# An edge network's first layer on two halves of the array, with ScalarE adding the bias

**Profiler page.** The page is one execution under the profiler, slowest core; times in us unless marked ns, Lnnn a source line. Parts: engine busy times, 40 slices in busy tenths (PEclk is TensorE's granted clock), DMA queues, the critical chain, the costliest instruction groups (busy, mean ns, idle before and its releaser), DMA issues.

```text
span 2527.2 us, 38948 instructions
## 1 busy us (share of the span) xinstructions
PE 2294.2 (91%) x12104; PEld 1900.0 (75%) x12104; DVE 2097.0 (83%) x4152; ACT 1618.1 (64%) x3112; POOL 1685.1 (67%) x1679
## 2 busy tenths in 40 slices
PE   4898999989999999989999999998999999999997
PEld 4777787878777777777777777777777777777776
DVE  7787888888888888888888888888888888888886
ACT  7566666666666666666666666666666666666664
POOL 7666666666666666666666666666666666666663
PEclk8999999999999999999999999999999999999998
DMA  9444444444444444444444444444444444444441
GB/s 312 129 130 128 135 145 131 139 129 146 132 135 134 131 141 140 134 132 138 142 135 131 143 135 137 133 138 137 138 132 138 135 141 133 138 133 136 141 138 57
DMA packets 136360, 349.31 MB, mean 138 GB/s; under 512 B 32018, under 2 KB 58324, under 8 KB 136148
## 3 DMA queue, kind: packets, MB, share of 16 engines
q0 software_dynamic: 77376, 211.39, 28.8%
q1 hardware_dynamic: 58772, 135.37, 16.1%
HBM read 333.82 MB, written 12.82 MB: 137 GB/s over the span
## 4 chain that ended last, share of the span: by engine, by line
DVE 33%; PE 28%; issue 16%; another core or an unknown queue 12%; ACT 9%; POOL 1%; DVEq 1%; DMA 0%; ACTq 0%; SPq 0%
DVE bank L694 11%; PE bank L856 9%; DVE mhl L704 9%; DVE oh L683 5%; PE bank L872 5%; DVE rlo L430 4%; ACT bank L602 3%; PE bank L852 2%; PE bank L854 2%; PE bank L850 2%; PE bank L828 2%; PE bank L829 2%; ACT mhl L609 2%; DVE hl L676 2%
## 5 line engine op out<-in xcount | busy, mean ns | idle before, releaser
L585 POOL DMA_INDIRECT hx<-gather_table,sidx x1612 | 1646.6, 1021 | 795.3 <-issue 395.5
L856 PE MATMUL bank<-wc,hf 128*128 128x256 f32 x3224 | 969.3, 381 | 22.8 <-issue 22.3
L694 DVE SCALAR_TENSOR_TENSOR bank<-bank,gt,hx 128x256 f32<-128x256 f32 x1612 | 681.2, 483 | 274.3 <-remote 160.4
L850 PE MATMUL bank<-wcr,hh 128*128 128x256 f32 x1612 | 706.0, 438 | 6.1 <-issue 5.4
L602 ACT COPY bank<-c 128x512 f32<-128x512 f32 x802 | 445.2, 588 | 207.6 <-DVE mhl L704 150.3
L595 ACT ACTIVATE hh<-bank 128x512 fp32r<-128x512 f32 x403 | 239.6, 595 | 522.8 <-remote 477.9
L704 DVE SCALAR_TENSOR_TENSOR mhl<-bank,mhl 128x512 fp32r<-128x512 f32 x806 | 516.1, 681 | 37.6 <-ACT mhl L609 24.0
L609 ACT ACTIVATE mhl<-bank 128x512 fp32r<-128x512 f32 x806 | 465.3, 603 | 114.2 <-DVE bank L694 78.1
L856 PEld LDWEIGHTS bank<-wc,hf 128*128 128x128 f32 x3224 | 497.8, 189 | 39.9 <-issue 38.8
L872 PE MATMUL bank<-mhl,oh 128*128 128x512 f32 x1612 | 456.8, 405 | 31.1 <-DVE mhl L704 24.6
L852 PE MATMUL bank<-wcr,hh 128*128 128x256 f32 x1612 | 454.7, 282 | 11.3 <-issue 10.3
(11 more groups left out here) (103 smaller groups left out, 1235.2 us busy)
## 6 DMA issues: line engine op xcount, KB each, us to landing
raw<-in_attr_m SPq DMA_DIRECT2D x202, 512.0 KB
hx<-gather_table,sidx POOLq DMA_INDIRECT x1612
x_sba<-in_x SPq DMA_DIRECT2D x12, 512.0 KB, 8.8
gather_table<-x_sba SPq DMA_DIRECT2D x12, 512.0 KB, 7.7
xt<-in_x SPq DMA_DIRECT2D x48, 128.0 KB
out<-xt SPq DMA_DIRECT2D x48, 128.0 KB
dst_i<-in_dst_m SPq DMA_DIRECT2D x1, 805.5 KB
sidx<-in_src_m SPq DMA_DIRECT2D x1, 805.5 KB
```

The source lines that it names most:

```text
L585: eng.indirect_dma_start(out=hx[:, u % NX, j, :], out_offset=None, in_=tables, in_offset=bass.IndirectOffsetOnAxis(ap=sidx[:, t:t + 1], ax ...
L694: last = eng.scalar_tensor_tensor(out=b, in0=b, scalar=gt[:, t:t + 1], in1=hx[:, u % NX, 2 * q + j, :], op0=ALU.mult, op1=ALU.add)
L850: eng.matmul(o, hh[:, u % 2, e0:e0 + P], wcr[:, 0, :], start=False, stop=False, skip_group_check=seeded)
L856: last = eng.matmul(o, hf[:, u % 2, e0:e0 + P], wc[:, 1, :], start=False, stop=(j == 1), skip_group_check=seeded)
```

**Old kernel.**

- median of 3 runs: 2531.38 us (2527.84 to 2531.51)
- profiled execution: 2528.9 us, span 2527.2 us
- PE (matrix products): 2294.2 us, 91%
- PEld (weight loads): 1900.0 us, 75%
- DVE (VectorE): 2097.0 us, 83%
- ACT (ScalarE): 1618.1 us, 64%
- POOL (GpSimd): 1685.1 us, 67%
- mean granted TensorE clock: 0.988 of full
- chain that ended last: DVE 33%, PE 28%, issue 16%, unknown queue 12%, ACT 9%

**Computes.**

```python
# 6,250 nodes of width D = 256, 206,250 edges sorted by dst, F = 64 edge features, float32
h = relu(layernorm(x))                           # gather table
polarity = clip(edge_attr[:, 0:1], 0, 1)
raw = edge_attr[:, 1:]                           # (E, 64)
e = relu(raw @ W_e1.T + b_e1) @ W_e2.T + b_e2    # 64 -> 256 -> 256
edge_emb = (e * (polarity + 0.01)) @ W_le.T + b_le
msg = relu(h[src] + edge_emb)
aggr = segment_sum(msg, dst)
u = (h + aggr) @ W_g1.T + b_g1
out = x + relu(layernorm(u) * ln_g + ln_b) @ W_g2.T + b_g2
```

**Patch.** The 512 edges of a unit are put as two times 256: edges 0 to 255 in partitions 0 to 63, edges 256 to 511 in partitions 64 to 127, each loaded once. Weights and raw values are rounded with a remainder each; per feature half there are three products (high with high, low weights with high values, high weights with low values), each as two matmuls of 64 rows and 256 columns, one for each edge half, in two PSUM banks. A bank now holds both feature halves of one edge half. ScalarE adds the bias while it takes the values out, and writes the first feature half twice: rounded (`hh`) and plain (`h0`); VectorE takes the remainder from these two in SBUF.

```diff
-        bank = [ctx.enter_context(nc.psum_tensor(f"bank{i}", [P, 512], F32)) for i in range(8)]
+        pair = ctx.enter_context(nc.psum_tensor("pair", [P, 2, 512], F32))
+        bank = [pair[:, 0, :], pair[:, 1, :]]
+        bank += [ctx.enter_context(nc.psum_tensor(f"bank{i}", [P, 512], F32)) for i in range(2, 8)]
...
-        raw = sb("raw", [P, NR, 1024], F32, early)
-        rhi = sb("rhi", [P, NM, 512], F32R, early)
-        rlo = sb("rlo", [P, NM, 512], F32R, early)
+        raw = sb("raw", [P, NR, 512], F32, early)
+        rhi = sb("rhi", [P, NM, 256], F32R, early)
+        rlo = sb("rlo", [P, NM, 256], F32R, early)
...
-            eng.tensor_tensor(rlo[F:P, u % NM, :], part(u)[F:P], rhi[F:P, u % NM, :].bitcast(F32),
+            eng.tensor_tensor(rlo[:, u % NM, :], part(u), rhi[:, u % NM, :].bitcast(F32),
                               ALU.subtract).then_inc(r_rl, 1)
...
+                def feature(k):
+                    return pair[:, :, D * k:D * k + D]
+
+                def halves(tile):
+                    return tile.rearrange("p (h n) -> p h n", h=2)
...
                     def hidden_high(u):
                         if u >= 2:
                             eng.wait_ge(r_l2, 2 * (u - 2) + 2)
-                        eng.wait_ge(r_l1, 2 * u + 1)
-                        eng.activation(hh[:, u % 2, :], LA[0][:, :], ACT.Relu).then_inc(r_hh, 1)
-                        eng.wait_ge(r_l1, 2 * u + 2)
-                        eng.activation(hf[:, u % 2, :], LA[1][:, :], ACT.Relu).then_inc(r_hf, 1)
+                        eng.wait_ge(r_l1, u + 1)
+                        eng.activation(halves(hh[:, u % 2, :]), feature(0), ACT.Relu, bias=b1[:, 0:1]).then_inc(r_hh, 1)
+                        eng.activation(halves(h0[:, u % 2, :]), feature(0), ACT.Relu, bias=b1[:, 0:1]).then_inc(r_h0, 1)
+                        eng.activation(halves(hf[:, u % 2, :]), feature(1), ACT.Relu, bias=b1[:, 1:2]).then_inc(r_hf, 1)
...
                         eng.wait_ge(r_hh, u + 1)
-                        eng.scalar_tensor_tensor(out=hl[:, u % 2, :], in0=LA[0][:, :], scalar=0.0,
-                                                 in1=hh[:, u % 2, :].bitcast(F32),
-                                                 op0=ALU.max, op1=ALU.subtract).then_inc(r_hl, 1)
+                        eng.wait_ge(r_h0, u + 1)
+                        eng.tensor_tensor(hl[:, u % 2, :], h0[:, u % 2, :], hh[:, u % 2, :].bitcast(F32),
+                                          ALU.subtract).then_inc(r_hl, 1)
...
                     def first_layer(u):
                         eng.wait_ge(r_rl, u + 1)
                         if u == 0:
-                            eng.wait_ge(r_one, 1)
                             eng.wait_ge(s_wt, 1)
+                        if u >= 1:
+                            eng.wait_ge(r_hf, u)
                         for k in range(2):
-                            if u >= 1:
-                                eng.wait_ge(r_hf if k else r_hl, u)
-                            eng.matmul(LA[k][:, :], w1r[:, 0, k * P:k * P + P], rhi[:, u % NM, :], start=True, stop=False)
-                            eng.matmul(LA[k][:, :], w1r[:, 1, k * P:k * P + P], rlo[:, u % NM, :],
-                                       start=False, stop=True).then_inc(r_l1, 1)
+                            for i, (w, r) in enumerate(((0, rhi), (1, rhi), (0, rlo))):
+                                for h in range(2):
+                                    last = eng.matmul(LA[h][:, D * k:D * k + D], w1r[F * h:F * h + F, w, k * P:k * P + P],
+                                                      r[F * h:F * h + F, u % NM, :], start=(i == 0), stop=(i == 2))
+                        last.then_inc(r_l1, 1)
```

More of the change, by code:

```diff
@@ L48, with gnn @@
 NODE_GROUPS = [(4 * g, min(4, NT - 4 * g)) for g in range((NT + 3) // 4)]
-def gnn(nc, x, src, dst, src_m, dst_m, pol_m, pol, first, attrT, attr_m, W_e1T, b_e1, b_e1r, W_e2, b_e2, W_leT, b_le,
+def gnn(nc, x, src, dst, src_m, dst_m, pol_m, pol, first, attrT, attr_m, W_e1T, b_e1, W_e2, b_e2, W_leT, b_le,
         W_g1T, b_g1, ln_g, ln_b, W_g2T, b_g2, out):
@@ L97, in setup @@
             wle = sb("wle", [P, 2, D], F32, c)
-            btmp = sb("btmp", [P, D], F32, c)
-            btmr = sb("btmr", [P, D], F32R, c)
             bg1 = sb("bg1", [1, D], F32, c)
@@ L120, in setup @@
                 (w1[0:F, :], W_e1T), (w1[F:P, :], W_e1T),
-                (btmp[0:1, :], b_e1r[None, :]), (btmp[32:33, :], b_e1r[None, :]),
                 (b1[:, :], b_e1),
@@ L155, in gpsimd @@
                 eng.memset(g2r[:, :].bitcast(F32), 0.0).then_inc(s_m, 1)
-                eng.memset(w1r[:, 1, :].bitcast(F32), 0.0).then_inc(s_m, 1)
                 eng.iota(iota_i[:, :], pattern=[[1, P]], base=0, channel_multiplier=0).then_inc(s_io, 1)
@@ L159, in gpsimd @@
                 eng.wait_ge(s_z, 3)
-                eng.wait_ge(s_m, 6)
+                eng.wait_ge(s_m, 5)
                 eng.wait_ge(s_io, 2)
@@ L190, in vector @@
                 eng.wait_ge(s_w, 16 * len(loads))
[L191 to L195, removed]
+                eng.wait_ge(s_m, 5)
+                link(eng, eng.tensor_copy(w1r[:, 0, :], w1[:, :]))
                 yield
-                eng.tensor_tensor(w1r[F:P, 0, :], w1[F:P, :], w1r[F:P, 1, :].bitcast(F32), ALU.subtract)
-                eng.tensor_tensor(w1r[32:33, 1, :], btmp[32:33, :], btmr[32:33, :].bitcast(F32),
-                                  ALU.subtract).then_inc(s_wt, 1)
+                eng.tensor_tensor(w1r[:, 1, :], w1[:, :], w1r[:, 0, :].bitcast(F32), ALU.subtract).then_inc(s_wt, 1)
                 yield
@@ L401, in gnn @@
         r_load = [sem(f"r_load{i}") for i in range(NR)]
-        r_one = sem("r_one")
         r_rh = sem("r_rh")
@@ L407, in gnn @@
         early = ExitStack()
-        raw = sb("raw", [P, NR, 1024], F32, early)
-        rhi = sb("rhi", [P, NM, 512], F32R, early)
-        rlo = sb("rlo", [P, NM, 512], F32R, early)
+        raw = sb("raw", [P, NR, 512], F32, early)
+        rhi = sb("rhi", [P, NM, 256], F32R, early)
+        rlo = sb("rlo", [P, NM, 256], F32R, early)
         def part(u):
-            return raw[:, (u // 2) % NR, 512 * (u % 2):512 * (u % 2) + 512]
+            return raw[:, (u // 2) % NR, 256 * (u % 2):256 * (u % 2) + 256]
         def loaded(eng, u):
@@ L423, in raw_high @@
             if u >= NM:
-                eng.wait_ge(r_l1, 2 * (u - NM) + 2)
+                eng.wait_ge(r_l1, u - NM + 1)
             eng.copy(rhi[:, u % NM, :], part(u)).then_inc(r_rh, 1)
@@ L478, in edge_path @@
                 hf = sb("hf", [P, 2, 512], F32, c)
+                h0 = sb("h0", [P, 2, 512], F32, c)
                 oh = sb("oh", [P, 3, 4, P], F32R, c)
@@ L488, in edge_path @@
                 r_hf = sem("r_hf", c)
+                r_h0 = sem("r_h0", c)
                 r_hl = sem("r_hl", c)
@@ L640, in _ @@
                     eng.wait_ge(s_o1, 16 * FIRST)
+                    eng.wait_ge(a["s_w"], a["n_w"])
                     hidden_high(0)
@@ L749, in finish @@
                                           ALU.add).then_inc(n_y, 1)
-                    eng.memset(rlo[0:F, :, :].bitcast(F32), 1.0).then_inc(r_one, 1)
                     own = a["vector"](eng)
@@ L1234 @@
     tiles = (E + 1023) // 1024
-    attr_m = _np.zeros((tiles, P, 1024), _np.float32)
     wide = _np.zeros((F, tiles * 1024), _np.float32)
     wide[:, :E] = w["edge_attr_65"][:, 1:].T
-    attr_m[:, 0:F, :] = wide.reshape(F, tiles, 1024).transpose(1, 0, 2)
-    attr_m[:, F:P, :] = attr_m[:, 0:F, :]
+    attr_m = _np.ascontiguousarray(wide.reshape(F, tiles, 2, 2, 256).transpose(1, 3, 0, 2, 4)).reshape(tiles, P, 512)
     data = [
@@ L1245 @@
         ("attrT", _np.ascontiguousarray(w["edge_attr_65"].T)), ("attr_m", attr_m),
-        ("W_e1T", _np.ascontiguousarray(w[p + "W_e1"].T)), ("b_e1", w[p + "b_e1"].reshape(2, P).T), ("b_e1r", w[p + "b_e1"]),
+        ("W_e1T", _np.ascontiguousarray(w[p + "W_e1"].T)), ("b_e1", w[p + "b_e1"].reshape(2, P).T),
         ("W_e2", w[p + "W_e2"]), ("b_e2", w[p + "b_e2"].reshape(2, P).T),
```

**Forecast.** The prediction took TensorE's stream as the first bound and VectorE's cycle as the second. About 40 us from TensorE and about 40 us of waits, off the kernel before, gave 2450 us, range 2395 to 2590.

**Outcome.** The edit cost 3.0% of the run time.

| | before | with the change |
|---|---|---|
| median | 2530.49 us (10 runs, 2527.37 to 2533.59) | 2608.63 us (9 runs, 2588.37 to 2627.34) |
| ratio | | 1.0296, 95% interval 1.0263 to 1.0329 |

The kernel became slower by about 78 us, outside the predicted range. Later, on two other chips, where the kernel before took 2565.47 and 2574.99 us, the ratio was 1.0161 (1.0125 to 1.0196) and 1.023 (1.0201 to 1.026): slower everywhere, by an amount that depends on the chip.

A forecast was written before the change was run, and what follows sets the result against it.

The forecast's parts named there:

- 0.20 us less per unit, 81 us in all: TensorE's first layer: six overlapping pairs take 0.72 us per unit where four long steps took 0.92.
- about 40 us from TensorE: TensorE's share of the forecast gain, after part of the 81 us is lost to emptying the array.
- A part of that: Switching TensorE between whole and half rows: some of at most 0.32 us per unit (129 us) comes back.
- a shorter stream of TensorE is a shorter kernel: Whole loop: the sum goes by TensorE first, about 93% busy mid-run, and by VectorE's cycle second.
- VectorE's saving: VectorE's raw-value remainder falls from 512 to 256 elements per partition: 0.2 us per unit, 80 us off VectorE.
- about 40 us of waits: Gaps shrink as VectorE no longer reads the bank TensorE waits for: about 40 us of the forecast gain.
- The gap of 0.77 us before a transposition: An idle stretch in the unit's chain, named among gaps that should shrink; no separate size given.
- ScalarE's second pass would be hidden: First feature half: about 160 us more ScalarE work, still near 70% busy; values 0.6 us later, about a unit of lead.
- The stated way to a slower kernel: TensorE's halves don't overlap: twelve steps take 1.44 us, 210 us more, about 2620 us; chance of slower overall 0.22.

**Why the prediction was wrong.**

**The main cause.** Per unit of 512 edges the first layer became twelve short products on half the array's rows instead of four long ones on all rows. On one chip, with every other part of the change in place, going back to four whole-row products (whose sums mix the two edge halves) took the kernel from 2629.5 to 2564.75 us, 0.9967 of the kernel before; this one part makes the whole loss and more. On another chip the same step back gave 0.9975.

**The step that failed: "0.20 us less per unit, 81 us in all", and "about 40 us from TensorE".** The forecast was that twelve half-row products run as six overlapping pairs, 0.72 us per unit instead of 0.92, and that a part of at most 0.32 us comes back because the array has to empty between whole and half rows. The mechanism was right as far as it went. The halves overlap (starts of a pair a few ns apart, pairs about 0.115 us apart), and emptying the array costs about what was bounded: as medians over the run the steps were 0.308 us into the first pair where the last pass before it alone takes 0.215, 0.224 us between the first two pairs and 0.209 us from the last pair to the segment sum, each where 0.115 would be the pair's own; together about 0.30 us. "A part of that" was the mis-sized term: nearly all of it comes back. From the last start of the second layer to the segment sum TensorE's stream takes 1.22 us where it took 1.15, 0.07 us or 28 us per run more instead of 40 us less. The Trainium skill, TensorEngine Tiling (Array Packing), Key Properties, says that changing the tiling mode drains TensorE and that different tiles load and multiply in parallel; the trace agrees with both, at 0.30 us for a change there and back.

**The premise beneath it: that a shorter stream of TensorE is a shorter kernel.** Eight half-row products instead of twelve (the product with the low weights left out) took 0.24 us per unit or 97 us per run out of that stretch, and on the same chip the kernel became only 8 us shorter (2605.68 to 2597.95 us; the kernel before took 2565.47). TensorE waited elsewhere, 124.8 us instead of 52.2 for VectorE's messages before the segment sum, and its granted clock (the mean over a run, as a share of full) was 0.956 instead of 0.982. At the lower of its two levels, 1.2 GHz, products of 256 columns started 0.21 to 0.22 us apart instead of 0.12, so the clock alone may have cost up to 59 us of the 97 (an estimate from these figures, for the case that TensorE sets the pace). In the kernel with four whole-row products TensorE waits 86.1 us for VectorE's messages and 79.3 us for ScalarE's last pass over the banks. The work goes round between TensorE, ScalarE and VectorE; most of what is saved on TensorE turns up as waits or as a lower clock. A longer stretch does count: 1.80 us of it, with tiny products added, cost 143 us against the four-product variant, for a stream longer by 0.65 us per unit or 260 us (at a lower clock too, 0.965 against 0.983).

**What no term had: TensorE held back, and its clock.** On one chip twelve half-row products are 65 us slower than four whole-row ones by the medians, at median granted clocks of 0.975 and 0.983; at nearly equal clocks (one execution each, 0.981 and 0.982) they are 42 us slower. Of that 28 us are the longer stretch. Some 14 us are left there; of the 23 us between the two figures up to 17 can be put down to the lower clock of the other runs (an estimate as above). In the traces of these two executions TensorE is held back far more often with the change: steps of over 0.65 us between products that wait for no semaphore came 115 times (86.3 us) against 8 times (6.9 us). Meanwhile the signals of finished products come late, and ScalarE and VectorE stand, in one such place for 2.62 and 2.02 us, and the granted clock falls to 1.2 GHz right behind it. On the chip of the first result the clock may weigh more: 0.967 in the median with the change, 0.988 in the profiled execution of the kernel before, by the same estimate up to 48 of the 78 us. On the two other chips the change ran at the higher clock (0.982 against 0.975, 0.975 against 0.971) and was slower by 40 and 55 us all the same.

**What stays open.** What holds TensorE back isn't known, nor whether a lower clock is a cause or only follows the waits. That the number of products does it is argued, not shown. Cutting the four whole-row products of 512 columns into eight of 256, with no half row and a stretch longer by 0.02 us, gave 1.0091 where the four gave 0.9967 and 0.9975, about 30 us; but 8 us of these are the longer stretch, up to 17 us the lower clock (0.976 against 0.983), and the two ran on different chips, while the ratio of the change itself goes from 1.0161 to 1.0296 over three chips. Nor does the number of held-back steps put the kernels in order: 80 in the kernel before, 24 and 30 in the two with eight products, and 42 in the change where it lost most. The queue that loads instructions, whose packets grow with the products (124 against 99), is no likely reason: in two traces of the change one of them is under way in the middle of 5 to 6% of the held-back steps, and at 5% of all moments. Twelve whole-row products in a stretch as long as the change's were not had: the try with tiny products made the stream longer.

**The other terms.** VectorE's saving was real and larger than said: the raw remainder fell from 694 to 421 ns, 110 us in all instead of 80, because its own line was not used for the estimate. But "about 40 us of waits" was worth only 6 to 10 us: with that saving, the halved loads and four products the kernel stood at 0.9975 and 0.9967. The gap of 0.77 us before a transposition, which was to shrink with VectorE's work, was put down to "issue" in its own row, and not to a wait for VectorE. The statement that ScalarE's second pass would be hidden held: added alone to the kernel before it gave 0.9996 (0.9987 to 1.0006), and leaving it out of the change left the kernel at 1.0223. The stated way to a slower kernel, that the halves don't overlap, named the right side and a near time, 2620 us, by luck: the trace refutes its reason.

**What to carry to other kernels.**

Half-row products pay for entering and leaving: here 0.30 us for both together, as much as two and a half of the pairs of 256 columns that they put side by side. Gather enough of them in one go, or keep fewer, longer products. Before shortening one engine's stretch in a loop over three engines, check by a kernel that is allowed to compute too little what the shorter stretch would bring at best: here eight products instead of twelve took 97 us off TensorE's stream and 8 us off the kernel. And put the granted clock beside every time that is compared: here runs of one kernel on one chip lay 33 us apart, 2638.99 us at a clock of 0.971 and 2605.95 us at 0.981.

**What was not expected of the hardware.**

- TensorE's products, and the semaphore signals of finished ones, at times come in steps of about 0.7 us (0.73 and 0.71 us in one unit) where nothing is waited for; this happens in the kernel before too.
- A whole-row product of 16 columns with its weight load took as long in the stream, about 0.11 us, as one of 256 columns (0.12 us).
- A step of 512 columns cut into two of 256 costs hardly any stream time (1.37 us for the stretch in both).
